# Cross attention on one core: scores in pairs and single heads, the maximum as a bias, another split of the sums

## The chip, the cores and the metric

One core of a Trainium2 chip runs the whole program in one launch. The metric is the time of one execution on the device, in microseconds, lower is better. All data are fp32; some matmul operands are typed fp32r.

## What is computed

A small perceiver block on x of 2 x 128 x 128 (batch, queries, features) with a context of 2 x 2048 x 128. Six residual layers follow each other. The change is in the fourth, a cross attention whose softmax runs over the queries (axis 1), not over the keys:

```
x = x + _L1_xattn_ref(_layernorm(x, axis=-1), ctx_1024, ctx_1024, Wq, bq, Wk, bk, Wv, bv, Wo, bo)
...
q = (queries @ Wq + bq).reshape(N, L, H, D)     # N=2, L=128, H=16, D=8
k = (keys @ Wk + bk).reshape(N, S, H, D)        # S=2048
v = (values @ Wv + bv).reshape(N, S, H, D)
sm = jnp.einsum('nlhd,nshd->nlhs', q, k) / math.sqrt(D)
sm = jax.nn.softmax(sm, axis=1)
attn = jnp.einsum('nlhs,nshd->nlhd', sm, v).reshape(N, L, H * D)
return attn @ Wo + bo
```

Since the softmax is over the queries, with keys on the partitions both the maximum and the sum of a head run along the free axis.

## The kernel before

The program is written engine by engine, with semaphores by hand; the order on each engine is the order of the code. The cross attention cuts the 2 x 2048 keys into 32 tiles of 128 keys (`TILES`, index `t`, 16 to a batch). The 16 heads are in four groups `g` of four (`GH`); the scores of a group fill one PSUM bank of 128 keys x (4 heads x 128 queries). The index `k = 4 t + g` counts the 128 groups.

One group goes round like this:

- PE: `scores(k)` (L1260) multiplies the keys `kst` with the queries `qst`, spread so that one matmul makes four heads, into bank `k % 6`.
- DVE: `maxima(k)` (L892) takes the maximum of each head over its 128 queries into `mD`.
- PE: `shift(k)` (L1267) subtracts it in PSUM, by a matmul of a negative identity with `mD` spread over the queries.
- ACT: for even groups `exps` (L671), one exponential of 512 columns; for odd groups `exps_heads` (L680), four of 128 columns, each with ACT's accumulator on, which gives the head's sum over the queries in `z` (an own instruction, the accumulator read, follows each).

For the even groups, 8 of 16 heads, POOL folds the exponentials of a tile twice (L515 from 128 to 64 columns a head, L522 to 32), and DVE adds up the rest, `sums(t)` (L897). DVE then takes the reciprocals (L910), POOL scales the values of the tile with them (`scale_values`, L508), and PE multiplies these with the exponentials, `apply(t)` (L1279, 16 matmuls), three tiles behind the scores, into bank 6 or 7 of its batch. At the end of a batch `heads_out(b)` (L917, DVE) masks the heads and `project_heads(b)` (L1287, PE) multiplies by Wo.

PE's order is, for each k: shift(k), scores(k + 3), and after each fourth group apply of the tile three back. DVE's order: four maxima per tile, with the sums and the reciprocal of two to three tiles before in between. Ahead of all that PE does `values(7)`, the last chunk of values, and ACT its copy `v_copy(7)` (L557), in front of its first exponential. SP loads the keys of two tiles at a time into one of three slots of `kst`, when the scores of the tiles before in that slot are done. 1/sqrt(8) is the immediate scale of every exponential.

## Time and profile before

| | us |
|---|---|
| median of 3 runs | 233.88 (231.83 to 234.68) |
| the profiled execution | 231.84 |
| its span | 230.0 |

| engine | busy, us | share of the span |
|---|---|---|
| PE (matmuls) | 216.9 | 94% |
| DVE | 168.9 | 73% |
| ACT | 154.4 | 67% |
| POOL | 106.0 | 46% |

The profile is one execution. Busy time of PE is modelled from pipelined matmuls, so a busy PE is not one at its peak. The records of ACT and DVE overlap by about 0.1 us, since one instruction begins while the one before it drains: the spacing of two starts is shorter than one duration. A shape is written partitions x elements. In rows on a group, the two numbers after the bar are busy time in us and the mean duration of one in ns, and after the next bar stands the idle time of the engine before them, with who ended it.

### The profile page before, as it was taken

The numbers are of one execution on the slowest core, as the hardware profiler recorded it, in microseconds if no ns is written. First come the engines' busy times: TensorE is split into PE (matmuls) and PEld (weight loads), VectorE is DVE, ScalarE is ACT, GpSimd is POOL, SyncE is SP. The second block draws the span as 40 slices with busy tenths as digits, with TensorE's granted clock in tenths as the row PEclk, the third lists the DMA queues.
The fourth block names the chain that finished last, engine by engine and source line by source line (L and its number), as shares of the span: only waits on it lengthen the run. The fifth ranks groups of instructions, "written<-read, shape, count | busy, mean of one in ns | idle before, by whom it ended". The sixth has DMA issues, their size and how long they took to land.

```text
span 230.0 us, 5226 instructions
## 1 busy us (share of the span) xinstructions
PE 216.9 (94%) x1692; PEld 145.1 (63%) x1692; DVE 168.9 (73%) x382; ACT 154.4 (67%) x679; POOL 106.0 (46%) x162
## 2 busy tenths in 40 slices
PE   5998898999997899999999999999998899999995
PEld 5865874474885445555555555555545469769994
DVE  2284665756648999999999999999985466466664
ACT  2246228537667999999999999999990155152331
POOL 4799015401120668777778777778761250200000
PEclk9999999999999999999999999999999999999999
DMA  6845007944910145497778433330000000000000
GB/s 183 296 90 108 0 0 205 235 117 121 287 50 6 34 113 140 111 214 148 190 133 254 115 93 94 93 93 3 1 1 3 0 3 3 0 0 3 0 0 23
DMA packets 36056, 20.47 MB, mean 89 GB/s; under 512 B 4761, under 2 KB 35134, under 8 KB 35902
## 3 DMA queue, kind: packets, MB, share of 16 engines
q1 hardware_dynamic: 35886, 20.08, 33.7%
q8 instruction: 13, 0.21, 0.4%
q14 instruction: 13, 0.11, 0.2%
q10 hardware_dynamic: 144, 0.07, 0.1%
HBM read 15.55 MB, written 4.33 MB: 86 GB/s over the span
## 4 chain that ended last, share of the span: by engine, by line
PE 68%; POOL 10%; issue 8%; DVE 6%; ACT 6%; DMA 1%; POOLq 0%; DVEq 0%; ACTq 0%
PE PS L1267 15%; PE PS L1279 14%; PE PS L1260 11%; PE PS L1398 3%; PE PS L1399 3%; PE PS L1077 3%; PE PS L1413 3%; ACT arena L680 3%; PE PS L1037 3%; POOL spread_r L465 2%; PE PS L1333 2%; PE PS L1176 2%; POOL vm L482 1%; ACT arena L671 1%; POOL minus_head L452 1%
## 5 line engine op out<-in xcount | busy, mean ns | idle before, releaser
L892 DVE TENSOR_REDUCE mD<-PS 128x4 fp32r<-128x512 f32 x128 | 82.7, 670 | 3.0 <-PE PS L1260 1.0
L680 ACT ACTIVATE arena<-PS 128x128 f32<-128x128 f32 x256 | 71.7, 357 | 0.0
L680 ACT ACTIVATION_READ_ACCUMULATOR arena<-PS 128x1 f32 x256 | 64.6, 290 | 0.0
L1267 PE MATMUL PS<-mD,minus_r 128*128 128x512 f32 x128 | 54.6, 428 | 0.3 <-DVE mD L892 0.3
L1260 PE MATMUL PS<-qst,kst 128*128 128x512 f32 x128 | 51.3, 402 | 2.5 <-DVE qst L876 1.2
L515 POOL TENSOR_TENSOR half<-arena 128x512 f32<-128x512 f32 x31 | 39.5, 1275 | 13.0 <-ACT arena L671 13.0
L671 ACT ACTIVATE arena<-PS 128x512 f32<-128x512 f32 x64 | 42.4, 662 | 0.0
L1267 PEld LDWEIGHTS PS<-mD,minus_r 128*128 128x128 f32 x128 | 24.0, 187 | 22.9 <-DVE mD L892 20.8
L1279 PE MATMUL PS<-arena,vs 128*32 128x256 f32 x512 | 33.8, 385 | 0.0
L1260 PEld LDWEIGHTS PS<-qst,kst 128*128 128x128 f32 x128 | 24.0, 188 | 8.6 <-ACT arena L680 3.4
L508 POOL TENSOR_TENSOR vs<-big,rz 128x128 f32<-128x128 f32 x32 | 13.0, 406 | 23.1 <-DVE rz L910 23.1
L1279 PEld LDWEIGHTS PS<-arena,vs 128*32 128x32 f32 x512 | 13.6, 109 | 15.8 <-POOL vs L508 9.6
L422 POOL TENSOR_TENSOR rstd<-mv,mhalf 128x2 f32<-128x2 f32 x6 | 4.2, 702 | 41.2 <-DVE mv L755 41.2
L522 POOL TENSOR_TENSOR quart<-half 128x256 f32<-128x256 f32 x31 | 22.7, 732 | 0.1
L720 ACT ACTIVATE arena<-PS,vcol 128x256 f32<-128x256 f32 (+1 forms) x17 | 7.9, 473 | 14.0 <-PE PS L1399 14.0
L897 DVE TENSOR_REDUCE z<-quart 128x8 f32<-128x256 f32 x31 | 13.0, 420 | 2.8 <-POOL quart L522 0.7
L982 DVE SCALAR_TENSOR_TENSOR arena<-PS,vcol,arena 128x256 f32<-128x256 f32 (+1 forms) x17 | 8.2, 483 | 8.2 <-ACT arena L720 8.2
L539 ACT COPY xnT<-PS 128x256 f32<-128x256 f32 x5 | 1.9, 373 | 13.6 <-PE PS L1308 8.2
L1398 PE MATMUL PS<-xnT,cxT 128*128 128x256 f32 x32 | 9.8, 387 | 0.0
L1413 PE MATMUL PS<-wd,arena 128*128 128x128 f32 x64 | 9.5, 276 | 0.1
L1399 PE MATMUL PS<-xnT,cxT 128*128 128x256 f32 x32 | 9.5, 379 | 0.0
L570 ACT COPY cxT<-PS 128x512 f32<-128x512 f32 x4 | 2.3, 586 | 10.6 <-PE PS L1044 10.6
(228 smaller groups left out, 356.5 us busy)
## 6 DMA issues: line engine op xcount, KB each, us to landing
kst<-kscr SPq DMA_DIRECT2D x64, 128.0 KB, 2.7
kscr<-khi SPq DMA_DIRECT2D x8, 256.0 KB, 3.5
kscr<-arena SPq DMA_DIRECT2D x8, 256.0 KB, 3.5
cx<-in_ctx_dram SPq DMA_DIRECT2D x2, 512.0 KB, 4.9
cx<-in_ctx_dram SPq DMA_DIRECT2D x1, 1024.0 KB, 7.4
wxq<-in_L_xattn_Wq_dram SPq DMA_DIRECT2D x4, 64.0 KB, 4.1
qst<-qsel SPq DMA_DIRECT2D x16, 16.0 KB
w<-in_L_attn_qkv_w_dram SPq DMA_DIRECT2D x1, 192.0 KB, 2.8
```

The costliest lines, as they stand in the source:

```text
L508: nc.gpsimd.tensor_tensor(vs[:, t % TSLOTS, :, :].rearrange("p g (h d) -> p (g h) d", h=GH), vx[:, t // NT, t % NT, :].rearrange("p (h d) ...
L515: nc.gpsimd.tensor_tensor(half[:, t % 2, :, :, :], ex[:, t % TSLOTS, 0:G:2, :, 0:T // 2], ex[:, t % TSLOTS, 0:G:2, :, T // 2:T], ALU.add). ...
L522: nc.gpsimd.tensor_tensor(quart[:, t % TSLOTS, :, :, :], half[:, t % 2, :, :, 0:T // 4], half[:, t % 2, :, :, T // 4:T // 2], ALU.add).the ...
L671: nc.scalar.activation(ex[:, t % TSLOTS, k % G, :, :].rearrange("p h t -> p (h t)"), PS[:, k % SBANKS, :], ACT.Exp, scale=SCALE).then_inc( ...
L680: last = nc.scalar.activation(ex[:, t % TSLOTS, k % G, h, :], PS[:, k % SBANKS, T * h:T * h + T], ACT.Exp, scale=SCALE, accum_out=z[:, t % ...
L892: v.tensor_reduce(mD[:, k % MSLOTS, :], PS[:, k % SBANKS, :].rearrange("p (h t) -> p h t", h=GH), AX.X, ALU.max).then_inc(d_max_ready, 1)
L1260: mm(PS[:, k % SBANKS, :], kst[:, t // 2 % KPAIRS, G * (t % 2) + g, :], qst[:, t // NT, g, :, :].rearrange("p h t -> p (h t)"), start=True ...
L1267: mm(PS[:, k % SBANKS, :], minus_r[:, :], mD[:, k % MSLOTS, :, None].broadcast_to([128, GH, T]), start=False, stop=True, skip_group_check= ...
L1279: last = mm(PS[32 * g:32 * g + 32, 6 + t // NT, 2 * T * part:2 * T * part + 2 * T], vs[:, t % TSLOTS, g, :], ex[:, t % TSLOTS, g, 2 * part ...
L1398: mm(PS[0:rows, 2 * (n % 3), 0:B * T], lg_, xf, start=True, stop=True)
L1399: mm(PS[0:rows, 2 * (n % 3), B * T:2 * B * T], lu, xf, start=True, stop=True).then_inc(f_gate_up_ready, 1)
L1413: last = mm(PS[:, 6 + b, 0:D], hh[:, n % 3, T * b:T * b + T] if n else hh[0:I, 0, T * b:T * b + T], wd[:, n - 1, :] if n else wds[:, :], s ...
```

## The change

In each tile the groups 2 and 3 are now a pair: two score matmuls into two neighbouring banks (2 and 3, or 4 and 5, in turn), one maximum over both, two shift matmuls, one exponential of 1024 columns. The groups 0 and 1 have one bank each, 0 and 1; their maximum is written negated into `msingle`, no shift matmul follows, and the four exponentials of a group take it as their bias, a column of 128 x 1 in SBUF. 1/sqrt(8) goes into the queries beforehand: a scale on the copy of the normalised x, and a bias vector `vcol_q` that one new DVE instruction scales. POOL and DVE sum the heads 7 to 15 (`HALVED`, nine heads: the pair and one single head), ACT's accumulator seven. In the last tile ACT's accumulator takes all eight single heads, and the pair's exponential comes first. POOL scales values after its two additions, no longer between them.

```
         kst = sb("kst", [128, KPAIRS, 2 * G, 128], F32R)
-        mD = sb("mD", [128, MSLOTS, GH], F32R)
+        mpair = sb("mpair", [128, 2, 2, GH], F32R)
+        msingle = sb("msingle", [128, 2, GH])
...
             for t in range(TILES - 1):
-                gp.wait_ge(d_exp_ready, 2 * t + 2)
-                nc.gpsimd.tensor_tensor(half[:, t % 2, :, :, :], ex[:, t % TSLOTS, 0:G:2, :, 0:T // 2],
-                                        ex[:, t % TSLOTS, 0:G:2, :, T // 2:T], ALU.add).then_inc(d_halves_ready, 1)
-                if t >= 1:
-                    scale_values(t - 1)
+                gp.wait_ge(d_exp_ready, t + 1)
+                heads = ex[:, t % TSLOTS, :, :, :].rearrange("p g h t -> p (g h) t")
+                nc.gpsimd.tensor_tensor(half[:, t % 2, :, :], heads[:, H - HALVED:H, 0:T // 2],
+                                        heads[:, H - HALVED:H, T // 2:T], ALU.add).then_inc(d_halves_ready, 1)
                 gp.wait_ge(d_halves_ready, t + 1)
                 if t >= TSLOTS:
                     gp.wait_ge(d_sums_ready, t - TSLOTS + 1)
-                nc.gpsimd.tensor_tensor(quart[:, t % TSLOTS, :, :, :], half[:, t % 2, :, :, 0:T // 4],
-                                        half[:, t % 2, :, :, T // 4:T // 2], ALU.add).then_inc(d_quarters_ready, 1)
+                nc.gpsimd.tensor_tensor(quart[:, t % TSLOTS, :, :], half[:, t % 2, :, 0:T // 4],
+                                        half[:, t % 2, :, T // 4:T // 2], ALU.add).then_inc(d_quarters_ready, 1)
+                if t >= 1:
+                    scale_values(t - 1)
...

-            def exps(u):
-                t, k = u // 2, 2 * u
-                act.wait_ge(d_shifted_ready, k + 1)
+            def pair_exps(t):
+                act.wait_ge(d_shifted_ready, t + 1)
                 if t >= TSLOTS:
                     act.wait_ge(d_applied, t - TSLOTS + 1)
                     act.wait_ge(d_quarters_ready, t - TSLOTS + 1)
-                nc.scalar.activation(ex[:, t % TSLOTS, k % G, :, :].rearrange("p h t -> p (h t)"), PS[:, k % SBANKS, :],
-                                     ACT.Exp, scale=SCALE).then_inc(d_exp_ready, 1)
-
-            def exps_heads(u):
-                t, k = u // 2, 2 * u + 1
-                act.wait_ge(d_shifted_ready, k + 1)
+                nc.scalar.activation(ex[:, t % TSLOTS, 2:G, :, :].rearrange("p g h t -> p (g h t)"),
+                                     PS[:, d_pair_banks(t), :].rearrange("p a s -> p (a s)"), ACT.Exp).then_inc(d_exp_ready, 1)
+
+            def single_exps(t, g):
+                act.wait_ge(d_single_max, 2 * t + g + 1)
                 if t >= TSLOTS:
+                    act.wait_ge(d_applied, t - TSLOTS + 1)
                     act.wait_ge(d_rsums_ready, t - TSLOTS + 1)
                 for h in range(GH):
-                    last = nc.scalar.activation(ex[:, t % TSLOTS, k % G, h, :], PS[:, k % SBANKS, T * h:T * h + T],
-                                                ACT.Exp, scale=SCALE,
-                                                accum_out=z[:, t % TSLOTS, k % G, h:h + 1])
+                    halved = t < TILES - 1 and GH * g + h >= H - HALVED
+                    last = nc.scalar.activation(ex[:, t % TSLOTS, g, h, :], PS[:, g, T * h:T * h + T], ACT.Exp,
+                                                bias=msingle[:, g, h:h + 1],
+                                                accum_out=None if halved else z[:, t % TSLOTS, g, h:h + 1])
                 last.then_inc(d_exp_sums_ready, 1)

-            for u in range(UNITS):
-                exps(u)
-                exps_heads(u)
+            for t in range(TILES):
+                if t == TILES - 1:
+                    pair_exps(t)
+                single_exps(t, 0)
+                single_exps(t, 1)
+                if t < TILES - 1:
+                    pair_exps(t)


...
+            link(v.tensor_scalar(vcol_q[:, :], vcol[:, V_XQ:V_XQ + G], SCALE, None, ALU.mult))
...
                 spread_queries(0, hf, (0, 1))
-            def maxima(k):
-                dve.wait_ge(d_scores_ready, k + 1)
-                if k >= MSLOTS:
-                    dve.wait_ge(d_shifted_ready, k - MSLOTS + 1)
-                v.tensor_reduce(mD[:, k % MSLOTS, :], PS[:, k % SBANKS, :].rearrange("p (h t) -> p h t", h=GH),
-                                AX.X, ALU.max).then_inc(d_max_ready, 1)
+            def pair_max(t):
+                dve.wait_ge(d_pair_scored, t + 1)
+                v.tensor_reduce(mpair[:, t % 2, :, :], PS[:, d_pair_banks(t), :].rearrange("p a (h t) -> p a h t", h=GH),
+                                AX.X, ALU.max).then_inc(d_pair_max, 1)
+
+            def single_max(t, g):
+                dve.wait_ge(d_single_scored, 2 * t + g + 1)
+                v.tensor_reduce(msingle[:, g, :], PS[:, g, :].rearrange("p (h t) -> p h t", h=GH),
+                                AX.X, ALU.max, negate=True).then_inc(d_single_max, 1)

             def sums(t):
                 dve.wait_ge(d_quarters_ready, t + 1)
-                v.tensor_reduce(z[:, t % TSLOTS, 0:G:2, :], quart[:, t % TSLOTS, :, :, :], AX.X, ALU.add).then_inc(d_sums_ready, 1)
+                v.tensor_reduce(z[:, t % TSLOTS, :, :].rearrange("p g h -> p (g h)")[:, H - HALVED:H],
+                                quart[:, t % TSLOTS, :, :], AX.X, ALU.add).then_inc(d_sums_ready, 1)

             def last_sums(t):
-                for n in range(2):
...
-            for u in range(UNITS):
-                t = (u - SLAG) // 2
-                if u >= SLAG and u % 2 == SLAG % 2:
-                    sums(t)
-                for k in (2 * u, 2 * u + 1):
-                    maxima(k)
-                if u >= SLAG and u % 2 == SLAG % 2:
-                    sums_reciprocal(t)
+            single_max(0, 0)
+            single_max(0, 1)
+            pair_max(0)
+            for t in range(TILES):
+                if t + 1 < TILES:
+                    pair_max(t + 1)
+                    single_max(t + 1, 0)
+                if t >= 1:
+                    sums(t - 1)
+                if t + 1 < TILES:
+                    single_max(t + 1, 1)
+                if t >= 1:
+                    sums_reciprocal(t - 1)
             heads_out(0)
-            sums(TILES - 2)
-            sums_reciprocal(TILES - 2)
             last_sums(TILES - 1)
...
-            def scores(k):
-                t, g = k // G, k % G
-                if k < G:
+            def scores(t, g, bank):
+                if t == 0:
                     pe.wait_ge(d_queries_dve_ready, 2 * (g // 2 + 1))
                     pe.wait_ge(d_queries_act_ready, 2 * (g // 2 + 1))
                     pe.wait_ge(d_q_parts_ready, g + 1)
-                if k == G:
+                return mm(PS[:, bank, :], kst[:, t // 2 % KPAIRS, G * (t % 2) + g, :],
+                          qst[:, t // NT, g, :, :].rearrange("p h t -> p (h t)"),
+                          start=True, stop=(g < 2), skip_group_check=True)
+
+            def pair_scores(t):
+                if t == 1:
                     pe.wait_ge(v_rows_ready, 6)
                 if t == NT:
                     pe.wait_ge(d_queries_spread, 16 * 16)
-                if k % (2 * G) == 0:
+                if t % 2 == 0:
                     pe.wait_ge(d_keys_loaded[t // 2 % KPAIRS], 64 * (t // 2 // KPAIRS + 1))
-                if k >= SBANKS:
-                    pe.wait_ge(d_exp_sums_ready if k % 2 else d_exp_ready, (k - SBANKS) // 2 + 1)
-                mm(PS[:, k % SBANKS, :], kst[:, t // 2 % KPAIRS, G * (t % 2) + g, :],
-                   qst[:, t // NT, g, :, :].rearrange("p h t -> p (h t)"),
-                   start=True, stop=False, skip_group_check=True).then_inc(d_scores_ready, 1)
-
-            def shift(k):
-
-                pe.wait_ge(d_max_ready, k + 1)
-                mm(PS[:, k % SBANKS, :], minus_r[:, :], mD[:, k % MSLOTS, :, None].broadcast_to([128, GH, T]),
-                   start=False, stop=True, skip_group_check=True).then_inc(d_shifted_ready, 1)
+                if t >= 2:
+                    pe.wait_ge(d_exp_ready, t - 1)
+                scores(t, 2, 2 + 2 * (t % 2))
+                scores(t, 3, 3 + 2 * (t % 2)).then_inc(d_pair_scored, 1)
+
+            def single_scores(t, g):
+                if t == 0:
+                    pe.wait_ge(d_keys_loaded[0], 64)
+                else:
+                    pe.wait_ge(d_exp_sums_ready, 2 * (t - 1) + g + 1)
+                scores(t, g, g).then_inc(d_single_scored, 1)
+
+            def shift(t):
+
+                pe.wait_ge(d_pair_max, t + 1)
+                for n in range(2):
+                    last = mm(PS[:, 2 + 2 * (t % 2) + n, :], minus_r[:, :], mpair[:, t % 2, n, :, None].broadcast_to([128, GH, T]),
+                              start=False, stop=True, skip_group_check=True)
+                last.then_inc(d_shifted_ready, 1)

...
-            for k in range(AHEAD):
-                scores(k)
+            single_scores(0, 0)
+            single_scores(0, 1)
+            pair_scores(0)
             values(7)
-            for k in range(2 * UNITS):
-                shift(k)
-                if k + AHEAD < 2 * UNITS:
-                    scores(k + AHEAD)
-                if k % 4 == 3 and k // 4 >= ALAG:
-                    apply(k // 4 - ALAG)
+            for t in range(TILES):
+                if t + 1 < TILES:
+                    pair_scores(t + 1)
+                shift(t)
+                if t + 1 < TILES:
+                    single_scores(t + 1, 0)
+                if t >= ALAG:
+                    apply(t - ALAG)
+                if t + 1 < TILES:
+                    single_scores(t + 1, 1)
             project_heads(0)
             for t in range(TILES - ALAG, TILES):
                 apply(t)
```

ACT's queue in the middle of the stage, one tile and the head of the next; `arena` is the memory of the exponentials, `PS` is PSUM, `z` the accumulator's target. Before:

```order
L671 ACTIVATE arena<-PS 128x512
L680 ACTIVATE arena,z<-PS 128x128 x4
L671 ACTIVATE arena<-PS 128x512
L680 ACTIVATE arena,z<-PS 128x128 x4
L671 ACTIVATE arena<-PS 128x512
```

The same place after the change:

```order
L687 ACTIVATE arena,z<-PS,msingle 128x128 x7
L687 ACTIVATE arena<-PS,msingle 128x128
L677 ACTIVATE arena<-PS 128x1024
L687 ACTIVATE arena,z<-PS,msingle 128x128 x7
L687 ACTIVATE arena<-PS,msingle 128x128
L677 ACTIVATE arena<-PS 128x1024
```

Two exponentials of 512 columns became one of 1024; the eight of 128 columns stand together and read `msingle` as well, the eighth without `z`.

PE's queue over one tile; `minus_r` is the negative identity. Before:

```order
L1267 MATMUL PS<-mD,minus_r 128x512
L1260 MATMUL PS<-qst,kst 128x512
L1267 MATMUL PS<-mD,minus_r 128x512
L1260 MATMUL PS<-qst,kst 128x512
L1267 MATMUL PS<-mD,minus_r 128x512
L1260 MATMUL PS<-qst,kst 128x512
L1267 MATMUL PS<-mD,minus_r 128x512
L1260 MATMUL PS<-qst,kst 128x512
L1279 MATMUL PS<-arena,vs 32x256 x8
```

After, two tiles:

```order
L1268 MATMUL PS<-qst,kst 128x512 x3
L1295 MATMUL PS<-mpair,minus_r 128x512 x2
L1268 MATMUL PS<-qst,kst 128x512
L1308 MATMUL PS<-arena,vs 32x256 x8
L1268 MATMUL PS<-qst,kst 128x512 x3
L1295 MATMUL PS<-mpair,minus_r 128x512 x2
L1268 MATMUL PS<-qst,kst 128x512
L1308 MATMUL PS<-arena,vs 32x256 x8
```

Two of four shifts are gone, and three scores stand in a row: the second single score of a tile and the pair of the tile after.

## Rows read from the trace of the kernel before

**Rows 1.** The page: span of the profiled execution.

```profile
span 230.0 us, 5226 instructions
```

**Rows 2.** Stretches, us: length, busy PE, PEld, DVE, ACT, POOL; PEclk, DMA share, GB/s.

```profile
70.00:73.00 3.00, 1.82 (x12) 1.74 (x13) 2.55 (x6) 1.66 (x5) 0.00 (x0) 1.00 0.02 5
...
122.74:125.89 3.15, 3.15 (x25) 1.76 (x24) 3.01 (x7) 3.15 (x20) 2.33 (x4) 1.00 0.86 251
```

**Rows 3.** Chain that ended last, in order of time, start of the stage: start us, us, what.

```profile
73.29 0.60 ACT arena L671
...
75.42 1.03 ACT arena L680 x8
...
81.01 0.49 ACT arena L671
```

**Rows 4.** Timeline, end of the stage: start us, us, engine line op out<-in xcount [idle before].

```profile
172.26 1.16 PE L1287 MATMUL PS<-wxo,otmp 128*128 128x128 f32 x8
...
172.75 0.27 ACT L680 ACTIVATION_READ_ACCUMULATOR arena<-PS 128x1 f32 x1
...
173.35 2.80 PE L1279 MATMUL PS<-arena,vs 128*32 128x256 f32 x48
...
176.22 0.69 DVE L917 TENSOR_TENSOR otmp<-PS,mask 128x512 f32<-128x512 f32 x1 [1.94 <-PE PS L1279]
```

**Rows 5.** The same chain further on: POOL before the stage, then two tiles apart.

```profile
43.05 11.22 issue
...
121.29 1.00 PE PS L1279 x16
...
124.43 1.00 PE PS L1279 x16
```

**Rows 6.** Groups of instructions by line and shape, ACT, whole program.

```profile
L618 ACT ACTIVATE arena<-PS 128x512 f32<-128x512 f32 x8 | 4.1, 602 | 2.4 <-PE PS L1136 2.4
...
L545 ACT ACTIVATE khi<-PS,vcol 128x512 fp32r<-128x512 f32 x8 | 5.5, 686 | 4.0 <-PE PS L1014 3.9
...
L614 ACT CAST mT<-PS 128x128 fp32r<-128x128 f32 x1 | 0.3, 266 | 0.6 <-PE PS L1129 0.6
...
L704 ACT ACTIVATE qt<-PS,norm_eps 128x128 f32<-128x128 f32 x2 | 0.7, 368 | 1.0 <-PE PS L1176 1.0
...
L574 ACT ACTIVATE arena<-PS,nmax 128x2048 f32<-128x2048 f32 x2 | 3.9, 1974 | 0.0
```

**Rows 7.** Timeline of ACT, instructions back to back: without a bias, then with one.

```profile
43.99 2.06 ACT L618 ACTIVATE arena<-PS 128x512 f32<-128x512 f32 x4 [1.21 <-PE PS L1136]
...
54.38 0.68 ACT L552 ACTIVATE arena<-PS,vcol 128x512 fp32r<-128x512 f32 x1
...
54.95 0.69 ACT L545 ACTIVATE khi<-PS,vcol 128x512 fp32r<-128x512 f32 x1
```

**Rows 8.** The page's costliest groups: DVE's and POOL's work per tile.

```profile
L892 DVE TENSOR_REDUCE mD<-PS 128x4 fp32r<-128x512 f32 x128 | 82.7, 670 | 3.0 <-PE PS L1260 1.0
...
L515 POOL TENSOR_TENSOR half<-arena 128x512 f32<-128x512 f32 x31 | 39.5, 1275 | 13.0 <-ACT arena L671 13.0
...
L522 POOL TENSOR_TENSOR quart<-half 128x256 f32<-128x256 f32 x31 | 22.7, 732 | 0.1
...
L897 DVE TENSOR_REDUCE z<-quart 128x8 f32<-128x256 f32 x31 | 13.0, 420 | 2.8 <-POOL quart L522 0.7
```

**Rows 9.** Timeline at the stage's start: score to reduction, and accumulator read to score.

```profile
72.83 0.39 PE L1260 MATMUL PS<-qst,kst 128*128 128x512 f32 x1
...
73.06 0.38 PE L1267 MATMUL PS<-mD,minus_r 128*128 128x512 f32 x1
...
73.25 0.69 DVE L892 TENSOR_REDUCE mD<-PS 128x4 fp32r<-128x512 f32 x1 [0.67 <-PE PS L1260]
...
77.64 0.33 ACT L680 ACTIVATION_READ_ACCUMULATOR arena<-PS 128x1 f32 x1
...
78.03 0.50 PE L1260 MATMUL PS<-qst,kst 128*128 128x512 f32 x1 [0.32 <-ACT arena L680]
```

## What I predict, and from what

> **What bounds the kernel now.** I read the page first, then the chain of waits, the busy time of one round, and the timelines of ACT, DVE and POOL over that round. The profiled execution took 231.84 us, its span 230.0 us. The windows give TensorE's granted clock as 1.00, the 2.4 GHz level [rows 1, 2]. The cross attention runs from ACT's first exponential at 73.29 [rows 3] to its last accumulator read, 172.75 + 0.27 = 173.02 us [rows 4]: 99.73 us for 32 tiles, or 3.12 us per tile.
>
> Two regimes fill this stretch. In the first tiles the chain stays on ACT alone: a 512-column exponential takes 0.49 us of it and the four 128-column ones with their accumulator reads 1.03 us (five such pairs stand between 73.29 and 81.01), so 1.52 us per half tile and 3.04 us per tile [rows 3]. From about 82 us on the chain goes round PE instead: it passes the apply of one tile at 121.29 and the next tile's at 124.43, 3.14 us apart [rows 5]. In that round DVE is busy 3.01 of 3.15 us, PE and ACT 3.15, POOL 2.33 [rows 2]. So PE, DVE and ACT are all within 0.15 us of the round. An engine that gets 0.5 us more work per tile must stretch the round; an engine that is relieved gives at most 0.1 us before ACT's own 3.04 us stops it.
>
> What is needed is therefore ACT's new sum per tile. Everything else only has to stay below it.
>
> **The change on ACT.** Before, one tile costs 2 x 0.49 + 8 x 1.03/4 = 0.98 + 8 x 0.2575 = 3.04 us. After it:
>
> 1. One exponential of 1024 columns replaces two of 512. The step from 128 to 512 columns sets the slope: alone, 0.602 us (L618) against 0.266 us (L614, a converting copy), which is 0.336/384 = 0.875 ns a column, and from 512 (L545) to 2048 (L574), with a bias in both, (1.974 - 0.686)/1536 = 0.84 ns [rows 6]. At 0.84 ns, the value of the step that also goes past 512, the second half adds 0.43 us, so the pair costs 0.49 + 0.43 = 0.92 us instead of 0.98: a gain of 0.06 us (0.04 at the other slope).
> 2. One of the eight heads loses its accumulator read. A 128-column exponential without one would follow the next after 0.487 - 384 x 0.84 ns = 0.164 us (0.487 is the spacing at 512 columns, below), so the read's share of the 0.2575 is 0.09 us: a gain of 0.09 us.
> 3. The eight single-head exponentials now take their bias from a column of SBUF, where before they had none. That is the term that decides. Standing alone, 512 columns from PSUM take 0.602 us without a bias column (L618) and 0.686 us with one (L545); 128 columns 0.266 and 0.368 us (L614, L704) [rows 6]. So the column costs 0.084 to 0.102 us whatever the width. The question is whether that lies beside the previous instruction. Back to back it does not: four L618 without a bias fill 2.06 us, hence a spacing of (2.06 - 0.60)/3 = 0.487 us, while L552 and L545 with a bias follow each other at 54.38 and 54.95, a spacing of 0.57 us [rows 7]. The difference, 0.083 us, is of the same size as that of the isolated ones. Per tile 8 x 0.088 = 0.70 us (I take 0.088, between 0.083 and 0.102). Bounds: 0 if the accumulator read in between hides it, which no row shows for this sequence, and 8 x 0.102 = 0.82 us.
>
> The Trainium skill (ScalarE: Activation LUTs, What ACT_TABLE_LOAD costs) says that an ACTIVATE with immediate scale and bias takes 186 ns + 0.833 ns a column, that each pointer operand adds about 93 ns, and that back-to-back ACTIVATEs overlap by about 93 ns. By it the eight bias columns would be an estimated 0.74 us per tile, where the rows make it 0.70. It is the rule that speaks against this change.
>
> New sum: 3.04 - 0.06 - 0.09 + 0.70 = 3.59 us per tile.
>
> **The other engines per tile.**
>
> - PE drops two of four shift matmuls and adds nothing, so it stays under its 3.14 us. What it drops was on the chain, but it gains nothing for the end while ACT needs 3.59.
> - DVE keeps the columns of its maxima (4 x 512). One reduction of 1024 saves one fixed part; from 0.670 us at 512 columns (L892) and 0.420 us at 256 (L897) the slope is 0.98 ns, so 0.67 + 0.50 = 1.17 us against 1.34, or 0.1 to 0.17 less. The sum over the quarters grows from 256 to 288 columns, +0.03 us. At most 3.01 us stays 3.01 [rows 8].
> - POOL's two additions go from 512 and 256 columns to 576 and 288. At (1.275 - 0.732)/256 = 2.1 ns a column they cost 1.41 and 0.80 us, 0.20 more together: 2.33 + 0.20 = 2.53 us busy, under 3.59 [rows 2, 8].
> - The new DVE instruction that scales four bias columns is about 0.2 us once, in a place where POOL, the next on the chain, then stands for 11.22 us [rows 5]: nothing on the end. If that cover were gone it would be 0.2 us.
>
> **Do the new waits hold ACT up?** Count from the end of one pair exponential. A group of four heads takes about 1.38 us, the pair 0.92, so group 0 ends at 1.38, group 1 at 2.7, the next pair at 3.6. A single bank is one buffer: its next score waits for the group's last exponential, and the next group waits for that score and its maximum. This loop is 1.38 for the exponentials, 0.06 until PE starts (77.64 + 0.33 to 78.03), 0.42 from score to reduction (72.83 to 73.25), 0.67 for the reduction (L892), 0.06 again until whoever waits for it starts: 2.59 us [rows 8, 9]. It has 1.00 us to spare in a period of 3.59. The spare could be lost on DVE, where the pair maximum of 1.17 us stands ahead: its banks are free at 0, its scores start at 0.06 and 0.28, and it runs from 0.70 to 1.87. The score of group 0 comes at 1.44 and its maximum ends at 2.54, needed at 3.59. The sums wait for POOL, 2.21 us after 0, and stand between the two single maxima; the score of group 1 comes at 2.76, behind the apply, and its maximum ends at 3.85, needed at 4.97. So ACT should not wait.
>
> **Ends of the stage.** At the start two scores, not one, stand on PE ahead of the last value chunk, whose copy is in front of ACT's first exponential. A score is followed by the next instruction of PE after 0.23 us (72.83 to 73.06, the shift behind it) [rows 9]: 0.23 us later. At the end ACT's last tile has all eight accumulator reads, +0.09 us. Before, from ACT's end at 173.02 to the final head mask at 176.22 it was 3.20 us [rows 4]. After, DVE's sums of tile 30 wait for POOL until 1.5 us ahead of ACT's end, the reciprocal and the mask of batch 0 follow, and project_heads(0) (1.09 us, 172.26 to 173.35) starts at -0.25, so the last 48 apply matmuls (2.80 us) end near +3.6: 0.45 us later [rows 4].
>
> **The sum.** 32 x 3.59 + 0.09 = 114.97 us instead of 99.73: +15.2. With 0.23 and 0.45 it is +15.9, that is 231.84 + 15.9 = 247.8 us. The profiled execution lies 2.0 us under the median of three, 233.88 (they range from 231.83 to 234.68), and I take half of this gap: 249.
>
> **Rivals.**
>
> *Hidden bias (15 in 100), ends on the other side.* The read of the bias column lies beside the accumulator read of the head before. For it: the accumulator read is a short instruction of its own between two exponentials, a sequence that no row with a bias shows. Against it: the spacings of rows 7. ACT would then need 2.89 us, and DVE, at 2.9 to 3.0 us, would share the bound. At 2.89 us per tile: 32 x 2.89 + 0.09 - 99.73 + 0.68 = -6.5, 225.3 us; at 3.00: -3.0, 228.8 us. The place is ACT's sequence of single heads; it decides for not slower where less than about 0.025 us of the 0.088 is left per head (ACT under 3.09 us), and for faster by over 2% at a round under 2.95 us.
>
> *The single bank's loop becomes the bound (7 in 100).* If DVE or PE reach the single score late by more than the 1.00 us to spare, ACT waits at the first group of each tile. For it: one bank per group where before six banks went round. Against it: the count above. With 0.3 us waited per tile it is +9.6, near 257 us.
>
> *PE's clock falls (3 in 100).* PE would be busy some 2.4 of 3.6 us. Against it: from 70 to 73 us it was busy 1.82 of 3.00 at 1.00 granted [rows 2]. At 1.2 GHz its 2.4 us would be 4.8, (4.8 - 3.12) x 32 = +54, about 286 us.
>
> **How the numbers follow.** ACT bound with the bias paid has 75 in 100, its own range 246 to 254 (0.083 to 0.102 us per head is 246.5 to 251.4, and up to 2 for the gap to the median). The rivals hold the rest. The range 240 to 257 takes the forecast, a half-hidden bias and the lower part of the bank loop, and leaves the fully hidden bias and the clock out, some 2 in 10. Within 2%, about what a measurement of this kernel can tell, would be a round of 2.95 to 3.25 us: 0.08. Faster 0.07, slower 0.85.
>
> **What would show it.** Right: ACT is busy without gaps at about 3.6 us per tile, single exponentials of about 0.37 us alone and 0.345 us apart, a pair at about 1.03 us alone, PE and DVE with idle time before the scores of single banks, put down to ACT. Wrong: exponentials 0.26 us apart (bias hidden), ACT idle on the single maximum (bank loop), a granted clock under 1.00, or POOL's halves above 1.6 us, where POOL would near the round.

## The result, and the profile after

The change made the kernel slower: median 251.76 us (251.67 to 252.63, four runs) against 234.28 us (231.83 to 234.77), a ratio of 1.080 with an interval of 1.074 to 1.086. Forecast were 249 us in a range of 240 to 257. The profiled execution took 251.70 us, 19.9 more than the one of before; the medians lie 17.5 us apart, and why the two differ is said at the end of the part on the prediction. Of all executions behind the numbers below, one of e3's four (278.04 us, at a mean granted clock of 0.955) was in a slower state, which its median includes and its ratio leaves out.

From the page of the changed kernel, with the same columns as [rows 1, 8]:

```profile
span 249.9 us, 4862 instructions
...
PEclk9998899999997569999999999999999999999999
...
L687 ACT ACTIVATE arena<-PS,msingle 128x128 f32<-128x128 f32 x256 | 100.3, 705 | 1.0 <-issue 1.0
...
L687 ACT ACTIVATION_READ_ACCUMULATOR arena<-PS,msingle 128x1 f32 x225 | 80.7, 541 | 0.0
...
L677 ACT ACTIVATE arena<-PS 128x1024 f32<-128x1024 f32 x32 | 44.5, 1389 | 0.2 <-PE PS L1295 0.2
...
L520 POOL TENSOR_TENSOR half<-arena 128x576 f32<-128x576 f32 x31 | 43.6, 1407 | 41.9 <-ACT arena L677 41.9
...
L902 DVE TENSOR_REDUCE mpair<-PS 128x8 fp32r<-128x1024 f32 x32 | 39.1, 1222 | 7.5 <-PE PS L1268 7.4
...
L525 POOL TENSOR_TENSOR quart<-half 128x288 f32<-128x288 f32 x31 | 24.8, 799 | 2.4
```

ACT's single-head exponentials (L687) now name `msingle`, their bias. A mean of 705 ns says nothing on what one costs, since each record begins before the ones ahead of it have ended (the timeline below shows it). The spacing of starts tells the cost. PEclk, in 40 slices of 6.25 us, falls in the 4th and 5th slice and in the 13th to 15th, where before all its digits were 9.

The chain that ended last, at the start of the stage, answers to [rows 3]: start, us, what.

```profile
75.21 2.81 ACT arena L687 x15
...
78.02 0.91 ACT arena L677
...
78.94 2.70 ACT arena L687 x15
...
81.63 0.91 ACT arena L677
...
85.25 0.92 ACT arena L677
```

As before, ACT alone carries it; but a round is now 0.91 for the pair and 2.70 for the eight single heads, 3.61 us (78.02 to 81.63), where it was 3.04 [rows 3] and then 3.14 [rows 5]. ACT's timeline, two starts of an exponential and the accumulator read between them:

```profile
142.29 0.81 ACT L687 ACTIVATE arena<-PS,msingle 128x128 f32<-128x128 f32 x1
...
142.54 0.65 ACT L687 ACTIVATION_READ_ACCUMULATOR arena<-PS,msingle 128x1 f32 x1
...
142.63 0.82 ACT L687 ACTIVATE arena<-PS,msingle 128x128 f32<-128x128 f32 x1
```

From 142.29 to 142.63 it is 0.34 us for a head with its read, against 0.2575 before. Busy time in stretches, to be held against [rows 2] (PE, PEld, DVE, ACT, POOL, then PEclk, DMA share, GB/s):

```profile
24.00:27.00 3.00, 3.00 (x16) 3.00 (x17) 0.27 (x1) 0.31 (x1) 0.00 (x0) 0.54 0.00 0
...
85.00:88.00 3.00, 2.59 (x6) 1.73 (x6) 2.39 (x6) 3.00 (x15) 1.95 (x3) 0.50 0.18 37
...
88.00:91.00 3.00, 3.00 (x19) 1.08 (x19) 1.81 (x3) 2.02 (x7) 2.02 (x3) 0.50 0.61 173
...
139.94:143.56 3.62, 3.11 (x26) 1.46 (x22) 3.10 (x7) 3.62 (x19) 2.58 (x4) 1.00 0.23 66
```

In a round late in the stage (last row) ACT is busy 3.62 of 3.62 us, DVE 3.10, POOL 2.58, PE 3.11. Who waited for whom between 110 and 172 us (us in total, times, longest):

```profile
PEld PS L1268 <- ACT arena L687: 17.8, 35, 0.6
...
POOL half L520 <- ACT arena L677: 17.3, 18, 1.0
...
DVE msingle L907 <- PE PS L1268: 6.1, 17, 0.4
```

These are the three largest. They end at ACT, or at PE after it, and no wait of ACT's own is among the nine of this stretch. The end of the stage, answering to [rows 4]:

```profile
192.22 0.25 ACT L687 ACTIVATION_READ_ACCUMULATOR arena<-PS,msingle 128x1 f32 x1
...
193.24 2.80 PE L1308 MATMUL PS<-arena,vs 128*32 128x256 f32 x48
...
196.11 0.69 DVE L931 TENSOR_TENSOR otmp<-PS,mask 128x512 f32<-128x512 f32 x1 [2.60 <-PE PS L1308]
```

ACT ends at 192.22 + 0.25 = 192.47, the last mask starts at 196.11, 3.64 us later.

**Where the time went.** Up to ACT's first exponential (75.21 against 73.29): +1.92 us. The stage to ACT's end, 117.26 against 99.73: +17.53. From there to the mask, 3.64 against 3.20: +0.44. After it, 53.79 against 53.78. Together 19.9.

### The profile page after: what moved, and what is told of

The parts are those of the page before. It is cut to its first block, busy times and chain, and to the rows that moved or that the text cites. A ratio compares the mean times of both kernels' runs of the same rounds, so it can differ in the third digit from the quotient of the medians.

```text
span 249.9 us, 4862 instructions
## 1 busy us (share of the span) xinstructions
PE 216.4 (87%) x1628; PEld 137.8 (55%) x1628; DVE 170.3 (68%) x350; ACT 170.7 (68%) x616; POOL 113.4 (45%) x162
## 4 chain that ended last, share of the span: by engine, by line
ACT 37%; PE 37%; POOL 9%; issue 9%; DVE 5%; DMA 1%; POOLq 0%; DVEq 0%; ACTq 0%
ACT arena L687 27%; ACT arena L677 8%; PE PS L1268 7%; PE PS L1308 4%; PE PS L1432 3%; PE PS L1094 3%; PE PS L1433 3%; PE PS L1447 3%; PE PS L1054 2%; POOL spread_r L469 2%; PE PS L1367 2%; PE PS L1193 1%; POOL vm L486 1%; POOL minus_head L456 1%; PE PS L1316 1%
## 5 line engine op out<-in xcount | busy, mean ns | idle before, releaser
L687 ACT ACTIVATE arena<-PS,msingle 128x128 f32<-128x128 f32 x256 | 100.3, 705 | 1.0 <-issue 1.0
L687 ACT ACTIVATION_READ_ACCUMULATOR arena<-PS,msingle 128x1 f32 x225 | 80.7, 541 | 0.0
L520 POOL TENSOR_TENSOR half<-arena 128x576 f32<-128x576 f32 x31 | 43.6, 1407 | 41.9 <-ACT arena L677 41.9
L907 DVE TENSOR_REDUCE msingle<-PS 128x4 f32<-128x512 f32 x64 | 44.0, 688 | 12.9 <-PE PS L1268 12.7
L677 ACT ACTIVATE arena<-PS 128x1024 f32<-128x1024 f32 x32 | 44.5, 1389 | 0.2 <-PE PS L1295 0.2
L902 DVE TENSOR_REDUCE mpair<-PS 128x8 fp32r<-128x1024 f32 x32 | 39.1, 1222 | 7.5 <-PE PS L1268 7.4
L525 POOL TENSOR_TENSOR quart<-half 128x288 f32<-128x288 f32 x31 | 24.8, 799 | 2.4
L1295 PE MATMUL PS<-mpair,minus_r 128*128 128x512 f32 x64 | 20.4, 402 | 0.0
L912 DVE TENSOR_REDUCE z<-quart 128x9 f32<-128x288 f32 x31 | 13.7, 443 | 1.7 <-POOL quart L525 1.7
L1295 PEld LDWEIGHTS PS<-mpair,minus_r 128*128 128x128 f32 x64 | 12.8, 202 | 3.2 <-DVE mpair L902 0.2
```

The costliest lines, as they stand in the source:

```text
L520: nc.gpsimd.tensor_tensor(half[:, t % 2, :, :], heads[:, H - HALVED:H, 0:T // 2], heads[:, H - HALVED:H, T // 2:T], ALU.add).then_inc(d_ha ...
L525: nc.gpsimd.tensor_tensor(quart[:, t % TSLOTS, :, :], half[:, t % 2, :, 0:T // 4], half[:, t % 2, :, T // 4:T // 2], ALU.add).then_inc(d_q ...
L677: nc.scalar.activation(ex[:, t % TSLOTS, 2:G, :, :].rearrange("p g h t -> p (g h t)"), PS[:, d_pair_banks(t), :].rearrange("p a s -> p (a ...
L687: last = nc.scalar.activation(ex[:, t % TSLOTS, g, h, :], PS[:, g, T * h:T * h + T], ACT.Exp, bias=msingle[:, g, h:h + 1], accum_out=None ...
L902: v.tensor_reduce(mpair[:, t % 2, :, :], PS[:, d_pair_banks(t), :].rearrange("p a (h t) -> p a h t", h=GH), AX.X, ALU.max).then_inc(d_pair ...
L907: v.tensor_reduce(msingle[:, g, :], PS[:, g, :].rearrange("p (h t) -> p h t", h=GH), AX.X, ALU.max, negate=True).then_inc(d_single_max, 1)
```

## The experiments

Shown times are medians of four executions (ten for e8); rounds and rows come from the profiled one. The kernel before, run beside them, had medians of 232.31 us with e1 to e4, 231.96 with e5 to e8, and 232.23 with e9 and e10.

### e1: the bias alone, in the kernel before

```diff
-                                                ACT.Exp, scale=SCALE,
+                                                ACT.Exp, scale=SCALE, bias=nobias[:, 0:1],
```

`nobias` is a column of zeros that POOL sets once at the start.

> The kernel before, with one thing added: its 256 single-head exponentials read a bias column of zeros (128 x 1 in SBUF); the maximum is still subtracted by the shift matmul, and the result is the reference's. Theory (a bias column costs ACT 0.088 us per exponential and nothing hides it): ACT needs 3.04 + 8 x 0.088 = 3.74 us per tile instead of 3.04, the round goes from 3.12 to 3.74, 32 x 0.62 = +19.8 us, so 252 us for the profiled 231.84. Rival (the accumulator read hides the bias, and the change is slow for another reason, such as its single banks): ACT stays at 3.04 and the time at 232 to 235 us.

Measured: 253.53 us, ratio 1.087 (1.080 to 1.094). ACT's timeline and the chain:

```profile
140.91 1.39 ACT L682 ACTIVATE arena<-PS,nobias 128x128 f32<-128x128 f32 x1
...
141.16 1.23 ACT L682 ACTIVATION_READ_ACCUMULATOR arena<-PS,nobias 128x1 f32 x1
...
141.25 1.40 ACT L682 ACTIVATE arena<-PS,nobias 128x128 f32<-128x128 f32 x1
```

```profile
141.20 0.23 ACT arena L673
...
144.97 0.22 ACT arena L673
...
148.74 0.23 ACT arena L673
```

The exponentials are 0.34 us apart (140.91 to 141.25), and the round is 3.77 us (141.20 to 144.97 to 148.74). The bias column alone makes the kernel before as slow as the change does. The forecast for this run was 252 us and 3.74. The one execution of e1 with a clock of 1.00 throughout took 252.22 us; the other three, 253.52 to 253.91, have a mean clock of 0.993, and the profiled one of them starts the stage 1.8 us late (75.08 against 73.29). So of the 21 us some 20 are the bias.

### e2: the change without the bias

```diff
-                                                bias=msingle[:, g, h:h + 1],
```

> The changed kernel with the bias left out: the maxima of the single heads are computed and waited for, but not subtracted, so the exponentials of 8 of 16 heads are not shifted. Theory (the bias column is the cost): spacing of the single heads 0.258 us with the accumulator read instead of 0.345, ACT 2.89 us per tile, DVE at 2.95 shares the bound, round about 2.95 instead of 3.62, 32 x 0.67 = 21 us less than 251.7: 230 us, less again if the clock does not dip. Rival (the single bank's loop, or DVE, bounds the round at 3.6): over 245 us, with ACT idle before the first single head of a tile.

Measured: 228.34 us, ratio 0.979 (0.973 to 0.985).

```profile
140.50 0.33 ACT L687 ACTIVATE arena<-PS 128x128 f32<-128x128 f32 x1
...
140.66 0.26 ACT L687 ACTIVATION_READ_ACCUMULATOR arena<-PS 128x1 f32 x1
...
140.75 0.34 ACT L687 ACTIVATE arena<-PS 128x128 f32<-128x128 f32 x1
```

```profile
141.99:144.87 2.88, 2.88 (x26) 1.46 (x30) 2.88 (x6) 2.88 (x18) 2.57 (x4) 1.00 0.56 157
```

The spacing is back at 0.25 us, and a round is 2.88 us (ACT's pairs start at 139.33 and 142.21), with PE, DVE and ACT all busy throughout. Banks, order and waits are those of the changed kernel, so the single bank's loop holds nothing up at 3.6 us. The two runs bracket the cause from both sides: +21 us with the bias alone, -23 us when only it is taken away. Against the kernel before, e2 is 2.1% faster, with an interval of 1.5 to 2.7%; it leaves the maximum of eight heads out.

### e4: twelve heads off ACT's accumulator

```diff
-HALVED = 9
+HALVED = 12
```

> The changed kernel with twelve heads summed over POOL and DVE instead of nine, so ACT's accumulator takes four; the buffer of the halves has one slot instead of two to make room. Theory (ACT is the bound at 3.62, an accumulator read is 0.09 us): 3.62 - 3 x 0.09 = 3.35 us per tile; POOL 1.81 + 1.00 + 0.41 = 3.2, DVE 3.1, both under it; 32 x 0.27 = 8.6 us less, 243 us. Rival (POOL is the hidden bound, its longer halves hold back ACT or DVE): no gain or a loss, 251 us or more.

Measured: 245.64 us, ratio 1.054 (1.047 to 1.060). POOL's timeline:

```profile
139.90 1.82 POOL L522 TENSOR_TENSOR half<-arena 128x768 f32<-128x768 f32 x1
...
141.80 1.01 POOL L527 TENSOR_TENSOR quart<-half 128x384 f32<-128x384 f32 x1
...
142.76 0.41 POOL L512 TENSOR_TENSOR vs<-big,rz 128x128 f32<-128x128 f32 x1
...
143.26 1.82 POOL L522 TENSOR_TENSOR half<-arena 128x768 f32<-128x768 f32 x1
```

The round is 3.36 us (139.90 to 143.26), as ACT's sum said (3.35), with POOL now at 3.24 of it. ACT has no wait in a round there, but the chain of the profile runs over POOL's two additions, so POOL is the next bound. Three accumulator reads less per tile are 6.1 us less in all; 8.6 were expected. The round gave its share, 32 x 0.26 = 8.3. Some 1.8 us of it are lost behind the stage, in the projection and the last applies of its chain:

```profile
184.44 2.08 PE PS L1318 x8
...
186.52 3.27 PE PS L1310 x48
```

In the changed kernel the same work takes 1.16 and 2.77 us (rows under e10) at a granted clock of 1.00. Here the clock is 0.52 from 184 to 186 us and 0.63 from 186 to 188, and the difference is 1.4 us; the projection also starts 0.4 us later after ACT's end.

### e3, e5, e6, e9: shifts in place of the bias

All four compute what the reference does and let ACT do its exponentials 0.25 us apart. What they differ in is the order on PE. e3, against the changed kernel:

```diff
+                    single_shift(t + 1, 0)
                     single_scores(t + 1, 1)
+                    single_shift(t + 1, 1)
```

> The changed kernel, but the single banks get their maximum by a shift matmul again, 512 columns each, and no bias; pairs, nine summed heads and the rest stay. Per tile: ACT 2.89, DVE 2.95, PE 8 x 0.22 + 1.0 = 2.78 us. The loop of a single bank is 1.03 + 0.06 + 0.42 + 0.67 + 0.06 + 0.42 = 2.66 us. Theory (bias is the cost, pairing is a small gain): round about 3.0, 99.7 - 96 = 3.7 us less in the stage than before, 229 to 231 us. Rival (one bank per single group is too few when PE, DVE and ACT take turns): ACT waits for its single banks, round 3.2 or more, 235 us or more.

Measured: 273.62 us, ratio 1.173 (1.162 to 1.184), the rival's side and far past its number. Timelines of PE, DVE and ACT:

```profile
141.64 0.48 PE L1301 MATMUL PS<-msingle,minus_r 128*128 128x512 f32 x1 [0.78 <-DVE msingle L907]
...
141.96 0.63 PE L1268 MATMUL PS<-qst,kst 128*128 128x512 f32 x2
...
142.63 1.23 DVE L902 TENSOR_REDUCE mpair<-PS 128x8 fp32r<-128x1024 f32 x1 [0.89 <-PE PS L1268]
...
140.66 0.28 ACT L688 ACTIVATE arena<-PS 128x128 f32<-128x128 f32 x1 [0.90 <-PE PS L1301]
...
145.03 0.28 ACT L688 ACTIVATE arena<-PS 128x128 f32<-128x128 f32 x1 [0.90 <-PE PS L1301]
```

The round is 4.37 us (140.66 to 145.03). The shift of bank 1 at 141.64 waits for DVE, and the pair scores of the next tile stand behind it, at 141.96; only then can DVE begin the pair maximum (142.63), and both single maxima stand behind that. PE and DVE take turns. e5 and e6 move these scores ahead of the shift (the diff, shortened, is against the changed kernel):

```diff
                 if t + 1 < TILES:
                     pair_scores(t + 1)
+                single_shift(t, 1)
                 shift(t)
                 if t + 1 < TILES:
                     single_scores(t + 1, 0)
-                if t >= ALAG:
-                    apply(t - ALAG)
+                if t >= ALAG:
+                    apply(t - ALAG, (0,))     # e6: whole
                 if t + 1 < TILES:
                     single_scores(t + 1, 1)
+                    single_shift(t + 1, 0)
+                if t >= ALAG:
+                    apply(t - ALAG, (1,))     # e5 only
```

> The same work as in e3 (single banks shifted by a matmul, no bias, the reference's result), in another order on PE: the pair of the next tile is scored before PE waits for the shift of single bank 1, the score of bank 1 stands ahead of the shift of bank 0, and the apply is split in two halves, one after the score of bank 0, one after the shift of bank 0. Theory (e3's round of 4.37 us came from PE's queue: pair scores behind a shift that waits for DVE, so DVE then waits for the pair): with that wait gone the round falls to the engines' sums, DVE 2.95, ACT 2.89, PE 2.78 us, so about 3.0; stage 96 us instead of 99.7, 229 to 232 us in all. Rival (a shift on one-bank singles is too long a loop whatever the order): round over 3.4, over 243 us.

> As e5, but the apply in one piece ahead of the score of single bank 1. By the queue theory the score of bank 1 comes 0.4 us later than it could and the shift of bank 0 with it: round 3.0 to 3.2 us, 230 to 237 us, slower than e5 by 0 to 5 us. By the rival no difference to e5, both over 243 us.

Measured: e5 248.67 us, ratio 1.069 (1.061 to 1.077); e6 242.85 us, 1.041 (1.033 to 1.048). The queue theory was right in its sign (25 and 31 us off e3) and too hopeful in size: rounds of 3.65 and 3.37 us, not 3.0. e5 lies where its rival put it (over 3.4 and over 243 us), e6 just under that. That e5 is the slower of the two was not expected, by either side. e9 tested one reason, that ACT waits in e5 for the second half of the apply before it may overwrite a slot. Against e5:

```diff
-ALAG = 3
+ALAG = 2
```

> e5 (singles shifted by a matmul, no bias, apply split) with the apply two tiles behind the scores instead of three. In e5 ACT waited 0.66 us per tile before its first single head, and by its timeline the score and shift it needed had long been issued; what ended just before was the second half of the apply, whose tile's exponentials share the memory that ACT is to write (four slots). Theory (the slot is the wait): with the apply one tile earlier the wait is gone and the round falls from 3.64 to 3.0 to 3.1 us: 32 x 0.55 = 17.6 us less than 248.7, 230 to 233 us. Rival (the shift's loop through PE and DVE is the wait): the round stays at 3.5 or more, 245 us or more.

Measured: 251.18 us, ratio 1.081 (1.075 to 1.087), the rival's side: 2.5 us slower than e5. PE's weight loads and ACT:

```profile
142.79 0.16 PEld L1313 LDWEIGHTS PS<-arena,vs 128*32 128x32 f32 x8 [0.92 <-POOL vs L513]
...
144.12 0.28 ACT L688 ACTIVATE arena<-PS 128x128 f32<-128x128 f32 x1 [0.49 <-PE PS L1301]
```

The wait only changed its place: PE now stands 0.92 us for POOL's scaled values, with the score of bank 1 and both shifts queued behind, and ACT waits 0.49 for a shift. So the slot theory did not give a better order. In e5's own trace ACT starts at 141.56 us, 0.12 us after the second half of the apply ends and 0.69 us after the shift it needs, as the theory has it; what a round of e5 would be with that wait alone gone stays open. None of these versions beats the kernel before.

### e7, e10: idle work for the clock

```diff
+            def fill(t):
+                if t < ALAG:
+                    pe.wait_ge(v_rows_ready, CHUNKS)
+                    mm(PS[:, 7, 0:256], ident[:, :], wT[:, 0:2, :]...)   # e7: 512 columns, twice
```

called behind each single score.

> The changed kernel with two idle matmuls of 512 fp32 columns into an unused bank behind each single score of the first three tiles (12 in all, 0.43 us each), to keep PE busy there. Theory (the granted clock fell to the 1.2 GHz level between 77 and 91 us because PE had too little to do, and PE was late for ACT when the applies began): clock 1.00 through the stage, ACT without the two gaps near 86 and 90 us, 1.1 us less: 250.6 instead of 251.7. Rival (the fall of the clock costs nothing, or the filler itself delays scores): 251.5 us or more.

> The changed kernel with a quarter of e7's idle work on PE in the first three tiles: one matmul of 256 fp32 columns (0.43 us) behind each single score, 6 in all. PE per tile there is about 1.3 + 0.86 = 2.2 us of 3.6, so it should not hold up ACT. Theory (the dip of the granted clock from 77 to 91 us costs 1.1 us): clock at 1.00 through the stage and 250.6 us, or the dip merely later. Rival (the filler is as costly as the dip): 251.5 us or more, or the clock dips all the same.

e7 measured 256.01 us, ratio 1.099 (1.092 to 1.106).

```profile
76.00:79.00 3.00, 2.28 (x6) 1.24 (x7) 1.07 (x2) 3.00 (x14) 0.03 (x1) 1.00 0.19 44
...
85.00:88.00 3.00, 3.00 (x12) 1.78 (x10) 1.83 (x3) 2.16 (x8) 0.85 (x3) 1.00 0.14 25
```

The clock stayed at 1.00 in these tiles, but I had taken an fp32 matmul of 512 columns for 0.43 us. The two behind a score show as four records and take 1.88 us, so one is about twice that. PE was full from 79 to 91 us, and ACT waited for its scores. It tells nothing on the price of the dip. e10, a quarter of the work, measured 252.81 us, ratio 1.088 (1.082 to 1.094), 1.1 us more than the change itself (0.4 us between the profiled executions, 252.07 against 251.70). Its windows:

```profile
85.00:88.00 3.00, 2.38 (x8) 1.34 (x8) 2.41 (x5) 3.00 (x16) 1.96 (x3) 1.00 0.18 35
...
190.00:194.00 4.00, 2.87 (x17) 2.19 (x21) 2.42 (x5) 1.45 (x9) 0.93 (x3) 0.61 0.00 0
```

The clock is 1.00 from 85 to 88, where it was 0.50. ACT starts its last eight single heads at 188.55, against 189.57 in the changed kernel: 1.0 us earlier, the price that was expected. But at the end of the stage the clock falls (0.61 from 190 to 194, where the changed kernel has 1.00). Projection and applies in the chain of e10, and then of the changed kernel:

```profile
191.13 2.08 PE PS L1321 x8
...
193.21 3.34 PE PS L1308 x48
```

```profile
192.15 1.16 PE PS L1316 x8
...
193.31 2.77 PE PS L1308 x48
```

2.08 and 3.34 us against 1.16 and 2.77: 1.5 us, which is more than was won. It is not shown that the filler brought this fall. e4 and e2, which have no filler, show one at the same place (e2 0.74 and 0.50 in the two stretches of 2 us from 167 to 171), and e4 has the early fall as well (0.50 from 79 to 88 us). Nor does idle time alone decide it: in the changed kernel PE is busy 0.00 of the 2 us from 190 to 192, and the clock stays at 1.00.

### e8: idle work early in the kernel before

```diff
-            attend(0, (0, 1))
+            attend(0, (0,))
+            for _ in range(8):
+                mm(PS[:, 0, 256:512], ident[:, :], cx[:, 0, 0:2, :]...)
+            attend(0, (1,))
```

> The kernel before, with eight idle matmuls of 256 fp32 columns on PE at about 21 us, in front of the wait for DVE's copy of the second chunk of probabilities. Theory (what makes some executions of either kernel 1.5 to 2.5 us longer is the clock falling at 21 to 27 us, where PE stands idle until POOL has made its constants): all runs near 231.9 to 232.5 us. Rival (another cause): runs near 234 us stay.

Its idle matmuls go into the bank that holds the unfinished sum of batch 0 in the first layer, and clear it; the work on each engine stays the same otherwise. Measured: 232.75 us, ratio 1.000 (0.997 to 1.004). In its ten executions the mean granted clock was 1.00 and none took more than 233.47 us. Of the 27 executions of the kernel before that ran beside all ten experiments, the four with a mean clock of 0.985 took 234.28 to 235.07 us, the seven with 0.993 took 231.86 to 234.26, and the sixteen with 0.998 to 1.000 took 231.74 to 232.43. So the spread of before goes with the clock, but for one execution (231.86 at 0.993). The runs near 234 us are gone, as the theory said, but not all came down to 232.5: six of the ten lie between 232.56 and 233.47. That spread, at one clock, is unexplained, and the filler gains nothing.

## Why the prediction was right, and where it was short

- **The bias on ACT**, 0.70 us per tile, 0.088 per exponential: right. The spacing went from 0.2575 to 0.34 us, the round to 3.613 us (ten rounds from 111.63 to 147.76) where 3.59 was forecast, and e1 and e2 show it from both sides. The Trainium skill (ScalarE: Activation LUTs, What ACT_TABLE_LOAD costs) gives about 0.093 us for a pointer operand, and the trace agrees: e1 shows 3.77 - 3.04 = 0.73 us for eight, 0.091 each. The accumulator read between two exponentials hides none of it, which no row of before could tell: here the prediction was a bet on rows of other sequences.
- **The pair**, 0.92 us: right, 0.91 in the chain. **The accumulator read**, 0.09 us: right, in e4 three of them are 0.26 us of the round.
- **POOL's and DVE's work**: right. Halves 1407 ns against 1.41 us, quarters 799 ns against 0.80; the pair maximum 1222 ns, where 1.17 was forecast. Neither reached the round. PE's work was right only in staying under it: busy 3.11 of 3.62 us, where the rival on the clock reckoned with 2.4.
- **No wait of ACT on the single banks**: right. The one long wait of ACT in the stage, 0.98 us ahead of 90.76, is not for a single bank, as below.
- **The tail**, 3.65 us forecast after ACT's end and 3.64 measured: right. **The start**, 0.23 us forecast: small and of the right sign. Of the versions of the changed kernel, e2, e5, e6 and e9 keep a clock of 1.00 ahead of the stage, and their first exponential starts at 73.65 to 73.81 us, 0.4 to 0.5 us after the 73.29 of before.
- **PE's clock**, given 3 in 100: this is the step that failed, in the form it had. I took the clock for all or nothing over the stage, argued from one stretch of 3 us. It fell for a part of it. In the first tiles PE has neither the dropped shifts nor an apply; it is busy 1.29 of the 3 us from 76 to 79, and the clock is at 0.50, the 1.2 GHz level, from 79 to 91. What this costs shows when the applies begin:

```profile
88.70 1.94 PE L1308 MATMUL PS<-arena,vs 128*32 128x256 f32 x16
...
90.76 0.37 ACT L687 ACTIVATE arena<-PS,msingle 128x128 f32<-128x128 f32 x1 [0.98 <-issue]
```

  ACT stands before its first exponential of the fifth tile. The maximum of that bank has been ready since 89.50 us; what ACT still needs is the slot of the first tile's exponentials (there are four slots), and the apply that frees it ends at 90.64. At the lower clock this apply takes 1.94 us, where one took 1.00 us at 1.00 before [rows 5]. Two rounds from 85.25 to 93.57 take 8.32 instead of 7.23 us, 1.09 too many. e10, at a clock of 1.00, has no such wait and gives the same 1.0 us.
- **Not in the sum at all**: the stretch ahead of the stage, where no line of the change does work that counts. There the chain is 1.5 us longer already at 36 us (the first copy of `xnT` for the second layer starts at 36.63 against 35.09), with the clock at 0.54 from 24 to 27 us where it was 1.00. PE had come to POOL's constants earlier and stood idle longer: busy 1.47 and 0.28 us in the two stretches of 3 us from 18 to 24, against 3.00 and 1.35 before. That alone does not decide it, as e5 is at 2.08 and 0.39 there and keeps 1.00. e1, e3, e4, e7 and e10 show the same fall in their profiles, e2, e5, e6 and e9 do not, so it comes and goes between kernels that differ only in what they do later. Whether the change makes it likelier was not tried. The profile of before is free of it, while three of the four executions of before in the first comparison took 233.88 to 234.77 us, times that in the later runs went with a lower mean clock (e8): that is the likely reason why the medians are 17.5 us apart and the profiles 19.9. Against the medians of before in the later runs, 231.96 to 232.31, the change costs 19.5 to 19.8 us.

The forecast sum was 247.8 us for the profiled 251.70. The 3.9 between them are 1.7 ahead of the stage, 1.1 of the clock in it, 0.7 in the round (32 x 0.023), and 0.4 at its first and last tile, where ACT waits 0.23 us for the last shift. The half gap of 1.1 us that I added for the median stood for none of these by name, so that the forecast of 249 came nearer by it is luck.

## What to carry to other kernels

A per-partition bias column is not free on ACT: where exponentials are short and many, it costs a third of each, and a matmul that subtracts the same value may be cheaper if PE has room, since PE's cost is paid once per bank and ACT's once per head. Before moving work off an engine that is on the chain, add up the others for one round: here three stood within 0.15 us of it, so even with the bias left out (e2) the whole change gained 4 us, and any cost on ACT went straight to the end. Look at PE's granted clock too when you relieve it: in the first tiles it fell in the changed kernel and in e4, and stayed at 1.00 where PE had a little more to do (e7, e10).

## What was not expected of the hardware

- The clock's falls are worth 1.1 to 1.6 us each, at three places (24 to 27 us, the first tiles, the end of the stage), and which of them an execution shows differs between versions that do the same work there. e10 removed the second and had the third; e4, without a filler, had all three.
- The order of the instructions on PE alone moves the round by 1.0 us: e3, e5 and e6 do the same matmuls, and their rounds are 4.37, 3.65 and 3.37 us.
